# Cross attention on one core: the order of work within a step is laid out anew

### Which function is being tuned?

```python
q = hidden_state @ Wq + bq
k = encoder_hidden_state @ Wk + bk
v = encoder_hidden_state @ Wv + bv
q = q.reshape(b, l, KVH, GROUPS, HD).transpose(0, 2, 3, 1, 4)
k = k.reshape(b, s, KVH, HD).transpose(0, 2, 1, 3)
v = v.reshape(b, s, KVH, HD).transpose(0, 2, 1, 3)
scores = jnp.einsum('bkgld,bksd->bkgls', q, k) * scale + encoder_attention_mask[:, :, None, :, :]
attn = jax.nn.softmax(scores, axis=-1)
out = jnp.einsum('bkgls,bksd->bkgld', attn, v)
out = out.transpose(0, 3, 1, 2, 4).reshape(b, l, H)
out = out @ Wo + bo
x = out + hidden_state
mu = jnp.mean(x, axis=-1, keepdims=True)
var = jnp.var(x, axis=-1, keepdims=True)
return (x - mu) * jax.lax.rsqrt(var + EPS) * gamma + beta
```

### What does the change do?

Every engine's list of tasks is laid out anew. On TensorE the projections of batch t + 2 move from beats 3 to 11 into beats 1 to 9; the output projection, before in beats 13 to 15 and 0 to 2 of the next step (its last three parts), moves into beats 10 to 15 of one step. The evacuations of q, the stores (q_out0 from beat 12 to 10, q_out1 from 14 to 13) and the reloads (stack0 from beat 13 to 11, stack1 from 15 to 14) follow. The bias is added to the residual in beat 11 instead of 14, on GpSimd ahead of the attention split attn3. Since c0 and c1 now have numbers below -16, one more step stands ahead of the loop, which holds only these, and the loop's bounds change. What is computed, and by which instructions, is the same.

```diff
-PE_WORK = [("mturn3", 16), ("y1.1", 33), ("y1.2", 33), ("y1.3", 34), ("k.0", -13), ("k.1", -13), ("mturn0", 4),
-           ("v.0", -11), ("v.1", -11), ("q0.0", -10), ("q0.1", -9), ("q1.0", -9), ("mturn1", 8), ("vturn", -7),
-           ("q1.1", -7), ("q2.0", -7), ("q2.1", -6), ("q3.0", -5), ("q3.1", -5), ("mturn2", 12), ("y0.0", 29),
-           ("y0.1", 29), ("y0.2", 30), ("y0.3", 31), ("y1.0", 31)]
-
-ACT_WORK = [("attn0", 16), ("c0", -16), ("c1", -15), ("x0", -14), ("x1", -13), ("attn1", 20), ("k", -10), ("v", -9),
-            ("attn2", 24), ("norm0", 41), ("vturn", -6), ("q0", -6), ("q1", -5), ("attn3", 28), ("q2", -4), ("q3", -3),
-            ("norm1", 46)]
-
-DVE_WORK = [("top3", 16), ("add0", 32), ("turn1", 17), ("scale1", 18), ("back1", 19), ("stats0", 35), ("top0", 4),
-            ("add1", 36), ("turn2", 21), ("scale2", 22), ("back2", 23), ("stats1", 39), ("top1", 8), ("turn3", 25),
-            ("scale3", 26), ("back3", 27), ("top2", 12), ("turn0", 13), ("scale0", 14), ("back0", 15)]
-
-POOL_WORK = [("attn0", 16), ("c0", -16), ("c1", -15), ("x0", -14), ("x1", -13), ("attn1", 20), ("k", -10),
-             ("attn2", 24), ("factors", 40), ("gamma0", 42), ("q0", -6), ("q1", -5), ("attn3", 28), ("q2", -4),
-             ("q3", -3), ("bias", 30), ("gamma1", 47)]
-
-SP_WORK = [("max3", 17), ("resid", 18), ("c", -29), ("x", -27), ("max0", 5), ("k_out", -8), ("mask", -7), ("max1", 9),
-           ("stack_k", -6), ("q_out0", -4), ("max2", 13), ("stack0", -3), ("q_out1", -2), ("out", 47), ("stack1", -1)]
+PE_WORK = [("mturn3", 16), ("k.0", -15), ("k.1", -15), ("v.0", -14), ("v.1", -13), ("q0.0", -13), ("mturn0", 4),
+           ("q0.1", -11), ("q1.0", -11), ("q1.1", -10), ("q2.0", -9), ("q2.1", -9), ("mturn1", 8), ("vturn", -7),
+           ("q3.0", -7), ("q3.1", -7), ("y0.0", 26), ("y0.1", 27), ("y0.2", 27), ("mturn2", 12), ("y0.3", 29), ("y1.0", 29),
+           ("y1.1", 30), ("y1.2", 31), ("y1.3", 31)]
+
+ACT_WORK = [("attn0", 16), ("x0", -16), ("x1", -15), ("attn1", 20), ("k", -12), ("v", -11), ("q0", -9), ("attn2", 24),
+            ("q1", -8), ("norm0", 41), ("vturn", -6), ("q2", -6), ("q3", -5), ("attn3", 28), ("norm1", 45), ("c0", -18),
+            ("c1", -17)]
+
+DVE_WORK = [("top3", 16), ("turn1", 17), ("add1", 33), ("scale1", 18), ("back1", 19), ("stats0", 35), ("top0", 4),
+            ("turn2", 21), ("scale2", 22), ("back2", 23), ("stats1", 39), ("top1", 8), ("turn3", 25),
+            ("scale3", 26), ("back3", 27), ("top2", 12), ("turn0", 13), ("scale0", 14), ("back0", 15), ("add0", 31)]
+
+POOL_WORK = [("attn0", 16), ("c1", -16), ("x0", -15), ("x1", -14), ("attn1", 20), ("k", -12), ("attn2", 24), ("q0", -8),
+             ("factors", 40), ("q1", -7), ("gamma0", 42), ("q2", -5), ("bias", 27), ("attn3", 28), ("q3", -4),
+             ("gamma1", 45), ("c0", -17)]
+
+SP_WORK = [("max3", 17), ("resid", 18), ("c", -30), ("x", -28), ("max0", 5), ("k_out", -10), ("mask", -7), ("max1", 9),
+           ("stack_k", -7), ("q_out0", -6), ("stack0", -5), ("max2", 13), ("q_out1", -3), ("stack1", -2), ("out", 47)]
...
-    STEPS_BEFORE = range(-2, 2)
-    LOOP_START, LOOP_END = 2, NB - 3
-    STEPS_AFTER = range(NB - 2, NB + 1)
+    STEPS_BEFORE = range(-3, 2)
+    LOOP_START, LOOP_END = 2, NB - 5
+    STEPS_AFTER = range(NB - 4, NB + 1)
...
-                        if isinstance(t, int) and t == -2 and name == "c1":
+                        if isinstance(b, int) and b == 0 and name == "c1":
...
-                        if isinstance(t, int) and t == -1 and name == "x1":
+                        if isinstance(b, int) and b == 1 and name == "x1":
                             act.wait_ge(w_in[4], 16)
                             nc.scalar.activation(wo[0][:, :, :], stage_wo, ACT.Copy).then_inc(wo_high, 1)
...
```

More of the change, by code:

```diff
@@ L351, in _ @@
                 scan_load(i)
+            step(-3, 1, None)
             step(-2, 0, None, scan_load)
@@ L363, in _ @@
                     sp.wait_ge(mask_loaded, 16 * (b + 1))
-            for t in STEPS_BEFORE[1:]:
+            for t in STEPS_BEFORE[2:]:
                 step(t, t % 2, general)
-            with sp.Fori(LOOP_START, LOOP_END - 2, 2) as t:
+            with sp.Fori(LOOP_START, LOOP_END, 2) as t:
                 step(t, 0, general)
                 step(t + 1, 1, general)
-            for t in range(NB - 4, NB + 1):
+            for t in STEPS_AFTER:
                 step(t, t % 2, general)
@@ L693, in step @@
                             act.wait_ge(bias_scaled, 1)
-                        if isinstance(t, int) and t == -2 and name == "x1":
+                        if isinstance(b, int) and b == 0 and name == "x1":
                             for half in range(2):
                                 weight_high(2 + half, stage_wq, wq, SCALE, slice(half * H // 2, (half + 1) * H // 2))
-                        if isinstance(t, int) and t == -1 and name == "x1":
+                        if isinstance(b, int) and b == 1 and name == "x1":
                             act.wait_ge(w_in[4], 16)
@@ L708, in steps @@
                     step(t, t % 2, general)
+            step(-3, 1, False)
             step(-2, 0, False)
```

### What did one profiled run look like?

One profiled execution on the slowest core, in us unless ns is written; L12 is line 12 of the kernel. 1 busy time (PEld: TensorE's weight loads), 2 busy tenths in 40 slices (PEclk: granted clock), 3 DMA queues, 4 the chain that ended last, 5 costly groups with the idle time before them and its releaser, 6 DMA issues.

```text
span 749.9 us, 12220 instructions
## 1 busy us (share of the span) xinstructions
PE 633.3 (84%) x3746; PEld 338.4 (45%) x3746; DVE 569.6 (76%) x815; ACT 412.0 (55%) x615; POOL 338.4 (45%) x365
## 2 busy tenths in 40 slices
PE   3358698989989898988989898988989898987882
PEld 3336154544535354544545453544545453542331
DVE  3455687877878797878978797878878787977741
ACT  4313565565746566565747565565747565654551
POOL 5231223363554536363644545363635545350527
PEclk8657899998999999999999999999999999988877
DMA  8771625344272726354361727354362727062011
GB/s 307 225 219 37 171 95 133 109 139 140 76 188 66 201 82 163 112 148 128 93 196 65 198 65 174 95 162 128 101 175 74 187 65 198 31 164 42 4 56 57
DMA packets 58843, 94.97 MB, mean 127 GB/s; under 512 B 14400, under 2 KB 36928, under 8 KB 58816
## 3 DMA queue, kind: packets, MB, share of 16 engines
q1 hardware_dynamic: 58816, 94.66, 44.7%
HBM read 64.23 MB, written 29.36 MB: 125 GB/s over the span
## 4 chain that ended last, share of the span: by engine, by line
PE 48%; DVE 16%; DMA 15%; issue 11%; SPq 5%; POOL 2%; ACT 1%; DVEq 1%; POOLq 0%; ACTq 0%
PE s_pair L487 16%; PE work_bank L465 14%; DMA q_stack<-q_scratch 12%; PE sum_bank L520 11%; DVE tops L731 6%; PE work_bank L472 5%; DVE max_rows L751 2%; DVE max_rows L753 2%; SPq L300 2%; DVE neg_max L745 2%; SPq L262 2%; PE turn_bank L532 1%; DVE stats L791 1%; SPq L263 1%; DMA q_scratch<-q_parts 1%
## 5 line engine op out<-in xcount | busy, mean ns | idle before, releaser
L731 DVE TRANSPOSE_TENSOR_REDUCE tops<-s_pair 128x32 f32<-128x1024 f32 x256 | 318.9, 1246 | 117.9 <-PE s_pair L487 117.4
L637 ACT ACTIVATE probs<-s_pair 128x1024 f32<-128x1024 f32 x256 | 262.2, 1024 | 264.1 <-PE s_pair L487 263.8
L487 PE MATMUL s_pair<-q_stack,k_stack 50*128 50x512 f32 (+1 forms) x1024 | 203.4, 473 | 83.7 <-DMA q_stack<-q_scratch 49.0
L487 PEld LDWEIGHTS s_pair<-q_stack,k_stack 50*128 50x128 f32 (+1 forms) x1024 | 82.9, 196 | 204.3 <-DVE tops L731 100.6
L520 PE MATMUL sum_bank<-probs,v_ones 128*32 128x512 f32 x1024 | 149.3, 656 | 1.1 <-ACT probs L637 1.1
L398 POOL TENSOR_TENSOR attn_l<-attn,attn_h 128x256 fp32r<-128x256 f32 x64 | 47.2, 737 | 181.3 <-ACT attn_h L667 181.3
L465 PE MATMUL work_bank<-xT_h,wq_h 128*128 128x256 f32 x256 | 82.1, 321 | 3.9 <-DVE wq_l L809 3.9
L465 PE MATMUL work_bank<-xT_l,wq_h 128*128 128x256 f32 x256 | 73.9, 289 | 0.0
L465 PE MATMUL work_bank<-xT_h,wq_l 128*128 128x256 f32 x256 | 73.7, 288 | 0.0
L429 POOL TENSOR_TENSOR q_parts<-q_full,q_parts 128x256 fp32r<-128x256 f32 x64 | 46.9, 733 | 52.0 <-ACT q_full L655 52.0
L465 PEld LDWEIGHTS work_bank<-xT_h,wq_h 128*128 128x128 f32 x256 | 50.3, 196 | 39.7 <-issue 39.7
(11 more groups left out here) (72 smaller groups left out, 812.4 us busy)
## 6 DMA issues: line engine op xcount, KB each, us to landing
q_scratch<-q_parts SPq DMA_DIRECT2D x32, 512.0 KB, 4.8
q_stack<-q_scratch SPq DMA_DIRECT2D x64, 256.0 KB, 4.0
c_full<-in_ctx_cols SPq DMA_DIRECT2D x16, 512.0 KB, 3.8
x_full<-in_x_cols SPq DMA_DIRECT2D x16, 512.0 KB, 3.3
q_stack<-q_scratch SPq DMA_DIRECT2D x64, 128.0 KB, 4.9
resid<-in_x SPq DMA_DIRECT2D x16, 512.0 KB, 4.2
out_y<-normed SPq DMA_DIRECT2D x15, 512.0 KB, 2.8
k_scratch<-k_parts SPq DMA_DIRECT2D x16, 256.0 KB, 2.1
```

What stands on the lines that cost most here:

```text
L487: last = nc.tensor.matmul(dst[:, h, :], k_stack[par][r, grp, st * P:(st + 1) * P], q_stack[par][r, GROUPS * grp + 2 * pair:GROUPS * grp + ...
L637: nc.scalar.activation(probs[:, 2 * (i % 4):2 * (i % 4) + 2, :], s2_pair[:, :, :], ACT.Exp).then_inc(exp_done, 1)
L731: nc.vector.tensor_reduce(tops[:, grp, st, :].rearrange("p (k n) -> p k n", k=2)[:, :, 16 * pair:16 * (pair + 1)], s1_pair[:, :, :].rearra ...
```

### How long did it take before?

| what | before |
|---|---|
| time, median of 3 runs (range) | 751.18 us (750.93 to 755.37) |
| the profiled execution's own time | 751.69 us |
| its span | 749.9 us |
| TensorE (PE) busy | 633.3 us, 84% |
| VectorE (DVE) busy | 569.6 us, 76% |
| ScalarE (ACT) busy | 412.0 us, 55% |
| GpSimd (POOL) busy | 338.4 us, 45% |
| mean granted TensorE clock | 0.917 of full speed |

### Faster or slower?

The edit saved 3.0% of the run time.

| what | before | after |
|---|---|---|
| time, median (range) | 753.09 us (750.93 to 755.37, 4 runs) | 731.87 us (724.17 to 733.70, 4 runs) |
| ratio to before | 1 | 0.9698, 95% interval 0.962 to 0.9777 |
| profiled execution: span | 749.9 us | 730.5 us |
| TensorE busy | 633.3 us | 627.7 us |
| VectorE busy | 569.6 us | 575.7 us |

The kernel is 21 us faster; 41 us had been forecast, with 730 as the upper end. Where runs of a kernel fell into the chip's slower state they are left out of its figures, which happened once (747.00 us, the kernel before with the reload ahead of the third maximum); the kernel with stores and reloads late has a single run, whose state is not known.

What follows compares the result with a forecast made beforehand. TensorE was taken to set the pace in the steady part. A gain of 2.7 us in each of 14 steps, 38 us, plus some 3 us at the start gave 751 - 41 = 710 us, 8 in 10 between 696 and 730.

Steps and rivals of the forecast that it cites:

- The wait that the change removes: TensorE's wait each step for the reload of q, 2.6 us, should go with store and reload two beats earlier.
- term for new losses: Per step, 1.4 us lost to VectorE's beats holding TensorE back, the bias ahead of the last split and a closer fourth product.
- the forecast's 2.7 us: Gain left per step in 14 steps, 38 us, out of up to 4.1 us regained.
- the clock's 1.5 us: Sums, scores and output products run slower on TensorE behind the reload wait, some 1.5 us per step, which should go too.
- VectorE as the next limit: VectorE, busy 36.2 us of 43, has little slack at a period near 38 us and will hold TensorE back.
- The bias: GpSimd adds the bias (2.35 us) directly ahead of the last attention split, counted within 1.4 us of losses per step.
- the very end: The last drain on GpSimd was expected to stay about as it is.
- The start: Some 3 us gained from the longer wait of 8.3 us at the kernel's start.
- What held the reload back: In SyncE's queue the reload of q, 5.8 us, is issued only behind the third maximum's rows, in beat 13.
- Rival forecast: Bunched output projection waits some 5 us per step against 4.1 regained, ending near 765 us; slower by over 1%: 0.04.

### Why the direction was right and the size was wrong

**The wait that the change removes.** The forecast said that TensorE stood 2.6 us in each step for the reload of q from DRAM, and that storing and reloading two beats earlier would end this. That is right. Ten such waits from 200 to 600 us, 26.4 us, are gone after the change, and with only the stores and reloads put back into their old beats they return (21.7 us in ten) and the kernel takes 763.5 us (one run) instead of 731.9.

**The main cause of the missing half.** The step of the forecast that failed is its term for new losses: 1.4 us per step, looked for at VectorE's beats and at the bias, which left a gain of 2.7 us in each of 14 steps, 38 us. The measured gain was 0.8 us per step in the ten steady steps from batch 3 to batch 13 (41.7 to 40.9). What ate the rest is an order in GpSimd's list that the forecast put at nothing: the first part of the projection k (k.0) moved two beats, from beat 3 to beat 1, while the task that makes the low part of the second half of the context (c1), which k.0 needs (cT_l in the rows), moved only one, from beat 1 to beat 0, and stayed behind the attention split attn0. GpSimd stands idle 3.2 us for attn0's input, for the last 2.2 us with c1's input ready, and TensorE waits 1.6 us for the result in each step (16.1 us in ten steps, 28.5 us in all). With this one task placed ahead of attn0 the kernel takes 706.7 us, 25 us less (20 us by the two ratios to the runs of before), and the period is 39.0 us instead of 40.9, 2.7 us below the kernel before. That this equals the forecast's 2.7 us is in part luck, since two of its other terms were both too large: the clock's 1.5 us and the 1.4 us of losses, of which this kernel shows about 1.0 (0.6 us more for VectorE, 0.4 for the split).

GpSimd did not take the c1 that was ready, and that fits the page "PSUM — Partial Sum Buffer" of the Trainium skill, section "Engine vs sequencer instructions": "ScalarE/VectorE/GpSimdE queues are strict FIFO." The trace agrees: 3.17 us idle ahead of attn_l, with cT_h written at 360.94 us.

**The clock.** The forecast booked 1.5 us per step of slow products behind the old wait and expected most of it back. That stretch was read in one step and booked for every step. In fact the clock fell in seven of the ten steady steps, and these lasted 41.8 us on average, the other three 41.7: TensorE was busy 38.4 us instead of 36.9, but waited 0.7 to 0.9 us for VectorE instead of 1.3 to 2.5. So as far as these ten steps show, in the kernel before the slow products cost a step almost nothing net. The granted clock from 200 to 600 us was 0.97 before and 0.97 after: the new stall, though shorter (1.6 us against 2.6), brings nearly as many visits to the lower of the two levels, and here they cost 1.5 us each (steps of 41.5 us against 40.0). After one of these waits the twelve products of k took 2.89 us (granted clock 0.50 from 324 to 327 us), after another, at the full clock, 1.68 us:

```profile
322.28 1.27 POOL cT_l L393
323.68 2.89 PE work_bank L466 x12
...
363.84 1.28 POOL cT_l L393
365.24 1.68 PE work_bank L466 x12
```

With the wait for c1 taken away too the clock is 1.00 from 200 to 600 us. Of the 1.9 us per step that this brought, an estimate of 0.9 us is the clock (six of ten steps at 1.5 us) and 1.0 the rest. Here that saving came with the last stall removed, not with the first. The Trainium skill, "TensorE: Matmul & The Clock Gate", section "What's actually happening", puts the grant down to how busy the array has been recently, between 1.2 and 2.4 GHz; the trace agrees in that the slow products begin behind a wait and that the level is 1.00 where there are no such waits.

**VectorE as the next limit.** The forecast said VectorE had little slack at a period near 38 us. In the fastest kernel it is busy 360.5 of 400 us, and TensorE waits for it 17.5 us there, 1.7 us a step against 1.1 after the change. The direction is right, but VectorE was not what ate the gain: with the wait for c1 out, the period fell by another 1.9 us.

**The bias.** The forecast feared GpSimd's bias (2.35 us) ahead of the last attention split of a step. TensorE's wait for the splits is 0.4 us a step, of which putting the bias back behind that split takes away 0.1 us, and the period fell by 0.1 us. It does cost at the very end, where nothing hides it, and there the forecast expected no change: from the start of the last exponential to the end the kernel takes 29.4 us, against 24.5 before; with the bias put back 26.8. So about 2.6 us are the bias. Most of the rest are the last fifteen products of the output projection: they took 3.7 us before, take 5.9 us behind a stall of 4.3 us after the change, and still 5.3 us with the bias put back.

**The start.** The forecast had 3 us. The first exponential starts 5.9 us earlier, and batches 0 to 3 take 7.6 us less. The long first wait for the reload, 8.3 us before, is still 8.2 us, so it was not that wait that was shortened. No run isolated what did it.

**What held the reload back.** The forecast read the chain as the rows of the third maximum holding the reload in SyncE's queue. That is only half of it. With the reload put ahead of them in the kernel before, the wait fell only from 2.6 to 2.2 us a step, since the queue then waited for the store to land: the reload was issued 2.9 to 3.0 us behind its store, where it had been 3.2 to 3.4. So the store had to come earlier too, and that takes the earlier projections. An earlier store alone does not do it either: with the projections early and the reload still behind the maximum's rows, the store was issued 7.2 to 7.4 us ahead of the reload and TensorE still waited 2.2 us. Over the whole kernel the reload put ahead of the maximum gave 738.6 us against 752.8, most of it outside the steady steps, for a reason that was not isolated.

**Rival forecast.** That the output projection, bunched in beats 10 to 15, would lose some 5 us a step to the split and the evacuations did not come about: TensorE's waits for the split sum to 0.4 us a step, and none for the evacuations shows from 200 to 600 us.

### What carries over to other kernels?

When a consumer is moved to an earlier place, follow every input of it back through each engine's list: a producer that stands behind an unrelated task waits for that task's input even while its own is ready, and moving that one entry was worth about as much here (20 to 25 us) as the change had brought (21 to 23 us). When one wait is taken out, name the next one with a number before the gain is booked; read the clock's share over several steps and not in one, and do not count on it while a stall is left in the step. Where the end of a kernel has nothing to hide behind, as here with the bias (2.6 us), work that is not urgent belongs behind the last split, not ahead of it.

### What did the runs show of the hardware?

A stall of TensorE as short as 1.6 us, once per step of about 41 us, was enough to bring the granted clock down in six of ten steady steps and not in the others: those steps lasted about 41.5 us and the others about 40.0 us, with a mean clock of 0.97 as with stalls of 2.6 us. Without these stalls it stayed at 1.00 from 200 to 600 us, although TensorE still waited 17.5 us in 27 short pieces for VectorE.

A reload that stands in the queue directly behind the 512 KB store whose data it reads was issued 2.9 to 3.0 us after that store in the kernel before with the reload put first, and 3.2 to 3.6 us after it (4.5 once) in the changed kernel, with the queue waiting for the store's landing in between.
